# Dividing PSUM banks between the tiles that VectorE reads and the tiles that ScalarE reads

**Trace summary.** The page is one execution under the profiler, slowest core; times in us unless marked ns, Lnnn a source line. Parts: engine busy times, 40 slices in busy tenths (PEclk is TensorE's granted clock), DMA queues, the critical chain, the costliest instruction groups (busy, mean ns, idle before and its releaser), DMA issues.

```text
span 1019.9 us, 17571 instructions
## 1 busy us (share of the span) xinstructions
PE 787.0 (77%) x7033; PEld 350.7 (34%) x7033; DVE 675.2 (66%) x1185; ACT 470.4 (46%) x600; POOL 196.2 (19%) x257
## 2 busy tenths in 40 slices
PE   3578898879577677778878877787887678877767
PEld 2144454433222222233433322434442223342235
DVE  7485464765678777777566776775578587667433
ACT  2324343335234466655344565443456554446731
POOL 7310600003000412111012151121111511201120
PEclk9787878989987999999998789998999898999987
DMA  2422410110310020110000012100100311010000
GB/s 63 109 62 76 134 29 21 33 33 1 94 48 25 22 75 24 32 32 17 1 17 1 3 62 64 30 3 3 31 2 1 92 34 32 1 33 3 22 1 21
DMA packets 45568, 35.39 MB, mean 35 GB/s; under 512 B 10760, under 2 KB 45232, under 8 KB 45360
## 3 DMA queue, kind: packets, MB, share of 16 engines
q1 hardware_dynamic: 43104, 33.34, 11.6%
q10 hardware_dynamic: 2384, 0.94, 0.5%
HBM read 23.37 MB, written 10.49 MB: 33 GB/s over the span
## 4 chain that ended last, share of the span: by engine, by line
PE 53%; DVE 29%; ACT 7%; issue 4%; SPq 4%; DMA 2%; ACTq 1%; POOL 0%; DVEq 0%
PE pv_bank L609 14%; DVE neg_max L1259 10%; DVE neg_max_low_keys L1259 7%; PE wide_bank L551 6%; PE wide_bank L579 6%; PE wide_bank L827 3%; ACT probs L1039 3%; PE wide_bank L559 3%; PE wide_bank L843 3%; SPq L1002 3%; PE wide_bank L586 2%; PE wide_bank L642 2%; PE wide_bank L782 2%; DVE stats L1277 1%; PE single_bank L650 1%
## 5 line engine op out<-in xcount | busy, mean ns | idle before, releaser
L1039 ACT ACTIVATE probs<-wide_bank 128x1024 f32<-128x1024 f32 (+2 forms) x392 | 360.6, 931 | 361.1 <-PE wide_bank L579 239.3
L1259 DVE TENSOR_REDUCE neg_max<-wide_bank 128x4 f32<-128x1024 f32 (+3 forms) x256 | 269.5, 1070 | 158.0 <-PE wide_bank L559 157.0
L609 PE MATMUL pv_bank<-probs,v_all 128*9 128x512 f32 (+3 forms) x2112 | 221.2, 494 | 37.0 <-ACT pv_t L1019 34.8
L579 PE MATMUL wide_bank<-q_rows,k_rows 64*128 64x512 bf16 (+3 forms) x1056 | 147.9, 327 | 76.6 <-DVE neg_max L1259 35.9
L551 PE MATMUL wide_bank<-k_rows,q_rows 62*128 62x256 bf16 (+3 forms) x1024 | 149.3, 334 | 51.8 <-DVE neg_max L1259 17.3
L1259 DVE TENSOR_REDUCE neg_max_low_keys<-wide_bank 128x2 f32<-128x1024 f32 x128 | 154.2, 1220 | 49.2 <-PE wide_bank L551 48.4
L1682 POOL TENSOR_SCALAR_AFFINE_SELECT probs<-probs 128x512 f32<-128x512 f32 x128 | 82.5, 647 | 513.7 <-ACT probs L1039 513.5
L551 PEld LDWEIGHTS wide_bank<-k_rows,q_rows 62*128 62x128 bf16 x1024 | 40.8, 96 | 218.4 <-issue 78.0
L579 PEld LDWEIGHTS wide_bank<-q_rows,k_rows 64*128 64x128 bf16 x1056 | 44.9, 97 | 160.9 <-issue 47.4
L609 PEld LDWEIGHTS pv_bank<-probs,v_all 128*9 128x9 f32 x2112 | 31.7, 89 | 117.3 <-issue 56.9
L559 PE MATMUL wide_bank<-causal_n,ident_by_half 64*128 64x128 bf16 (+2 forms) x768 | 56.4, 227 | 0.0
(11 more groups left out here) (252 smaller groups left out, 795.6 us busy)
## 6 DMA issues: line engine op xcount, KB each, us to landing
qk_parts<-qk_split SPq DMA_DIRECT2D x12, 768.0 KB, 3.9
q_rows<-qk_parts SPq DMA_DIRECT2D x96, 48.0 KB
k_rows<-qk_parts SPq DMA_DIRECT2D x92, 48.0 KB
q_rows<-qk_parts SPq DMA_DIRECT2D x96, 32.0 KB
k_rows<-qk_parts SPq DMA_DIRECT2D x92, 32.0 KB
q_rows<-qk_parts SPq DMA_DIRECT2D x96, 16.0 KB
q_rows<-neg_max_rows SPq DMA_DIRECT2D x96, 4.0 KB
b_qkv_w<-L_attn_b_w_qkv SPq DMA_DIRECT2D x1, 1536.0 KB, 6.3
```

Of the source, the lines that this page charges most:

```text
L579: mm = nc.tensor.matmul(bank[:, e, u * nq:(u + 1) * nq], KA[g.par][rows, i, kb * P:(kb + 1) * P], QA[g.par][rows, c, i, q0 - c * CH:q0 - c ...
L609: mm = nc.tensor.matmul(pv[j * VW:j * VW + HD + 1, at:at + nq], VALL[:, g.heads.start + j, kb, :], PR[:, j, own:own + nq], start=new, stop ...
L1039: nc.scalar.activation(dst, src, ACT.Exp, scale=HSCALE).then_inc(A_RING.empty, 1)
L1259: v.tensor_reduce(dst[:, :, pairs[0]:pairs[0] + ni, qb], src[:, :, :, 0:nk], AX.X, ALU.max, negate=True).then_inc(D_RING.empty, 1)
```

**Starting point.**

- time, median of 3 runs: 1014.91 us (1006.94 to 1017.47)
- the profiled execution: time, span: 1021.61 us, 1019.9 us
- TensorE matmuls: 787.0 us busy, 77%
- VectorE: 675.2 us busy, 66%
- ScalarE: 470.4 us busy, 46%
- chain that ended last, by engine: TensorE 53%, VectorE 29%, ScalarE 7%

**Computes.**

```python
x = x + attn_a(layernorm(x), ...)     # local attention, latent attention, gate
x = x + ffn(layernorm(x), ...)        # x + causal attention, then x + MoE with SiLU and top-2 weights
x = x + attn_b(layernorm(x), ...)     # attention over channels, 16 heads of 64
x = x + ffn(layernorm(x), ...)
# local:  allowed = (dist > 0) & (dist <= 128);  attn = softmax(where(allowed, q @ k.T * scale, -1e9)) @ v
# causal: mask = triu(ones(s, s), 1);            attn = softmax(where(mask, -1e9, q @ k.T * scale)) @ v
```

**Change tried.** In the loop, while side work is under way, tiles that VectorE reads take the first two wide banks, and tiles that ScalarE reads take the third wide bank and the single bank. Narrow tiles of VectorE then take half of one of its wide banks instead of the single bank. Where no side work is under way, and outside the loop, all banks are shared by both, as before. The extra count that kept an `up` tile's bank from being chosen early (`hold`) is gone.

```diff
-    def place(self, pe, ring, n, wide, hold):
+    def place(self, pe, ring, n, wide):
         pairs = [(2 * k, 2 * k + 1) for k in range(len(self.wide))]
-        alone = 2 * len(self.wide)
+        alone = (2 * len(self.wide),)
+        if self.looping and not self.shared:
+            pairs = pairs[:2] if ring.first else pairs[2:]
+        halves = [(u,) for p in pairs for u in p]
         if wide:
             units = min(pairs, key=self.last)
-            bank = self.wide[units[0] // 2][:, :]
+        elif not self.looping:
+            units = min(halves + [alone], key=self.last)
+        elif ring.first and not self.shared:
+            units = min(pairs, key=self.last)[:1]
         else:
-            units = (alone,)
-            if self.looping and self.last(units) > self.now - 3:
-                units = min(pairs, key=self.last)[:1]
-            elif not self.looping:
-                units = min([(u,) for p in pairs for u in p] + [(alone,)], key=self.last)
...
+            units = alone if self.last(alone) < self.now - 2 else min(halves, key=self.last)
...
-            self.stamp[u] = self.now + hold
+            self.stamp[u] = self.now
...
-        D_RING = Ring(BANKS, sem("max_bank_full"), sem("max_bank_empty"))
-        A_RING = Ring(BANKS, sem("score_bank_full"), sem("score_bank_empty"))
+        D_RING = Ring(BANKS, sem("max_bank_full"), sem("max_bank_empty"), True)
+        A_RING = Ring(BANKS, sem("score_bank_full"), sem("score_bank_empty"), False)
...
-                bank = D_RING.fill(pe, f"{tag} up", wide=True, hold=1)
+                bank = D_RING.fill(pe, f"{tag} up", wide=True)
...
                 beside.turn(g.plan.us / g.plan.turns)
+                BANKS.shared = beside.work is None
                 pe_score_tile(pe, g, k, m)
```

More of the change, by code:

```diff
@@ L138, in __init__ @@
         self.now = 0
-        self.looping = False
+        self.looping = self.shared = False
     def last(self, units):
         return max(self.stamp.get(u, -9) for u in units)
-    def place(self, pe, ring, n, wide, hold):
+    def place(self, pe, ring, n, wide):
         pairs = [(2 * k, 2 * k + 1) for k in range(len(self.wide))]
-        alone = 2 * len(self.wide)
+        alone = (2 * len(self.wide),)
+        if self.looping and not self.shared:
+            pairs = pairs[:2] if ring.first else pairs[2:]
+        halves = [(u,) for p in pairs for u in p]
         if wide:
             units = min(pairs, key=self.last)
-            bank = self.wide[units[0] // 2][:, :]
-        else:
-            units = (alone,)
-            if self.looping and self.last(units) > self.now - 3:
-                units = min(pairs, key=self.last)[:1]
-            elif not self.looping:
-                units = min([(u,) for p in pairs for u in p] + [(alone,)], key=self.last)
-            u = units[0]
-            bank = self.single[:, :] if u == alone else self.wide[u // 2][:, u % 2 * 512:(u % 2 + 1) * 512]
+        elif not self.looping:
+            units = min(halves + [alone], key=self.last)
+        elif ring.first and not self.shared:
+            units = min(pairs, key=self.last)[:1]
+        else:
+            units = alone if self.last(alone) < self.now - 2 else min(halves, key=self.last)
+        u = units[0]
+        if wide:
+            bank = self.wide[u // 2][:, :]
+        else:
+            bank = self.single[:, :] if units == alone else self.wide[u // 2][:, u % 2 * 512:(u % 2 + 1) * 512]
         need = {}
@@ L171, with __init__ @@
 class Ring(Turns):
-    def __init__(self, banks, full, empty):
+    def __init__(self, banks, full, empty, first):
         super().__init__()
-        self.banks, self.full, self.empty = banks, full, empty
+        self.banks, self.full, self.empty, self.first = banks, full, empty, first
         self.taken = 0
@@ L180, in __init__, with fill @@
         self.where = []
-    def fill(self, pe, name, turn="side", wide=False, hold=0):
+    def fill(self, pe, name, turn="side", wide=False):
         self.filled += 1
@@ L186, in fill @@
         self.turns.append(turn)
-        self.where.append(self.banks.place(pe, self, self.filled, wide, hold))
+        self.where.append(self.banks.place(pe, self, self.filled, wide))
         return self.where[-1]
```

**Outcome.** Run time went up by 4.5%.

The changed kernel takes 1061.65 us (1054.45 to 1064.49), the kernel before 1016.19 us beside it: ratio 1.0449, 95% interval 1.0357 to 1.054. That is 45.5 us slower, outside the forecast range. The execution of the kernel before that was profiled was one of its slow ones (1021.61 us), so the two profiled spans lie only 41.2 us apart.

A forecast was written before the change was run, and what follows sets the result against it. The prediction took in-order TensorE, held by PSUM places with late readers, to set the loop's pace. It summed -34 + 20 + 2 to about -12 us at best, -8 us with moved waits: 1007 us, range 985 to 1024 us.

The forecast's parts named there:

- VectorE's narrow tiles: In the loop's side work, small tiles now taking one of VectorE's two wide banks were estimated to cost 2 us.
- score tiles were freed from VectorE: During the loop's side work, score tiles no longer inherit banks of recent maximum tiles, offering about 34 us.
- the late reader is nearly always VectorE: In the loop, PSUM places holding up TensorE nearly always await VectorE; score tiles waited 35.9 + 29.4 us for its reductions.
- most of this would be won: Of the 34 us offered in the loop, merely moved waits take only the step from -12 to -8 us.
- the score tiles' one bank: During the loop's side work, each score tile waits for the exponential before it, costing about 20 us.
- the sum: Over the loop's divided part, -34 + 20 + 2 gives about -12 us at best, -8 us with waits partly moved.
- its rival: In the loop, side copies delay ScalarE's exponential and the score bank: 1030 us; slower by over 1% had chance 0.23.
- the way to the other side: In the loop, side copies before the exponential make the score bank late on most tiles: 1030 us; over 1% slower, 0.23.

The follow-up runs named there:

- the strict division: The changed kernel with VectorE's narrow tiles taking the single bank again where it is free: 1044.2 us, ratio 1.0315 to the kernel before.

**Why the prediction was wrong.**

**The main cause.** The change gives each engine fixed PSUM places where both had drawn on one pool. Its two halves each cost about 3% alone: with only VectorE's narrow tiles moved into wide banks the kernel took 1039.15 us against 1010.7 us (28.5 us, ratio 1.0293), and with the wide banks divided but the narrow tiles back in the single bank 1044.2 us against 1012.68 us (31.5 us, ratio 1.0315). Together they cost 45.5 us. Every division that was run, 1032.74 to 1066.78 us, was slower than the pool. And in a stretch without side work, where the banks stayed pooled, 58.10 us were the same before and after.

**Right: score tiles were freed from VectorE.** The forecast took two waits of score tiles for VectorE, 1.24 and 1.32 us, in 34 us (the rows that it read cover 32 us) and offered some 34 us over the divided part. Waits of score tiles for VectorE's reductions fell from 65.3 to 36.0 us. That the late reader is nearly always VectorE held for score and maximum tiles only: the sums' bank waited 34.8 us for ScalarE's copies, which the change does not touch.

**Wrong: that most of this would be won.** The prediction let only about 4 us of it move elsewhere. In the profile maximum tiles waited 13.9 us longer for VectorE, row tiles (the small transposes of the maxima) 8.1 us and side tiles 7.3 us, 29.3 us in all against the 31.6 us that score tiles had won from VectorE on all its instructions. VectorE's busy time did not change (675.2 and 675.7 us). The sums agree with a wait that only met another tile of the same in-order engine. Two runs show such a move: with the second wide bank open to ScalarE's tiles too (narrow tiles back in the single bank), score tiles' waits for ScalarE fell from 47.3 to 5.3 us and their waits for VectorE rose from 39.5 to 67.3 us; with all three open to them, maximum tiles' waits for VectorE rose from 39.2 to 66.1 us.

**Right in kind, short in size: the score tiles' one bank.** It was priced at 20 us by the exponentials alone, and waits for exponentials rose from 0.7 to 23.4 us. Another 20.7 us came from ScalarE's copies of side tiles that stood in the same bank, which the sum left to its rival. But a wait is not a loss of time: with the exponential cut to an eighth in both kernels, the distance between them was 38.4 us where it had been 45.5 us, a difference within the noise. With ScalarE's tiles free to take any wide bank, VectorE held to two and the narrow tiles back in the single bank, score tiles' waits for ScalarE fell to 1.6 us, and the kernel still took 1049.85 us. With side tiles kept out of the score bank the changed kernel took 1066.78 us.

**Wrong by seven to fourteen times: VectorE's narrow tiles.** They were priced at 2 us, an estimate that no row gave. 28 of the 48 row transposes, 0.23 us each, took a wide bank where 2 had before. Alone this cost 28.5 us; put back in the single bank, the distance to the kernel before fell from 45.5 to 31.5 us. A narrow tile takes a place in the rotation until VectorE, working in order, comes to copy it; with the narrow tiles moved alone, row tiles waited 8.3 us for VectorE instead of 3.8 us. But the waits are the smaller part. In that run TensorE stood still 239.4 us and was busy 796.2 us, against 232.0 and 780.7 us in a profile at 1014.44 us of the kernel before with only the `up` tiles' extra count gone: 7.4 us of waiting and 15.5 us of the same matmuls taking longer. How the placing of these tiles brings the lower clock is not shown.

**Left out: TensorE's clock.** The sum counted waits only. Of the 41.2 us between the two profiled spans, 13.9 us are the same 7033 matmuls taking longer. Against the profile at 1014.44 us it is 20.2 us of busy time and 28.2 us of standing still. In three stretches of side work the granted clock was 0.73, 0.82 and 0.82 where it had been 0.87, 0.90 and 0.93, a mixture of its two levels (1.2 and 2.4 GHz), and a projection that took 2.05 us at a granted clock of 1.00 took 3.78 us at 0.50. The mean clocks of the two profiles, 0.906 and 0.903, hardly differ, but that before was of an execution of 1021.61 us; the seven executions of the kernel before with a median of 1012.68 us had 0.903 to 0.924, the four of the changed kernel 0.897 to 0.908. Nor is the mean clock all of it: at 0.903 the kernel before took 1019.61 us and the changed one 1062.85 us. Gaps between groups of matmuls that cycle through PSUM banks can make the clock fall and rise again, says the Trainium skill ("TensorE: Matmul & The Clock Gate", A second HAM failure mode). These stretches agree, with more waits and a lower clock together, but no run here changed the clock by itself.

**Half right: the way to the other side.** It named side copies on ScalarE in front of the exponential and 1030 us. Such waits appeared, but moving those side tiles away won nothing, and VectorE's narrow tiles, which cost more, were not in it.

**What stays open.** How the 31.5 us of the wide division split between ScalarE's one bank and VectorE's two is not settled: with one of VectorE's banks open to ScalarE as well the distance was 22.0 us, with all of them 39.5 us, and the intervals of both ratios overlap with that of the strict division. Dropping the extra count that had kept the `up` tiles' banks from early reuse cost about 6 us in the pool (1015.98 against 1010.33 us); that it costs as much in the division is not shown. The diff also lets a narrow tile that finds the single bank taken choose between the halves of the wide banks; this was not run by itself. How far each half costs by waits and how far by the clock is known only from single profiled executions.

**What to carry to other kernels.**

Where an in-order engine feeds two readers from one small pool of buffers, price a fixed division by what each reader's tiles will then wait for, on both sides: a wait taken off one kind of tile can come back on the next tile of the late reader. Count places, not bytes or durations: a tile of 0.23 us takes a whole place until its reader gets to it in its order, and here such tiles cost 28.5 us in the places of the large ones, so give them a place that the large ones don't rotate through. And add to the waits what the same matmuls cost at a lower clock: here 15.5 us of the profile of that run, against 7.4 us of waiting.

**What the runs showed of the hardware that had not been expected.**

TensorE's busy time is not a constant of the program: the same 7033 matmuls took 779.1 us with the second wide bank open to both engines (narrow tiles back in the single bank) and 804.3 us in the changed kernel with ScalarE's side tiles kept to the single bank, with mean granted clocks of 0.919 and 0.903. Executions of one kernel also differ in the clock: of the changed kernel's four, that of 1054.45 us ran at 0.908 and that of 1064.49 us at 0.897.
